# Cross-attention over a context: the loop's work regrouped in pairs of heads, with one block of extra work in each slot

## The chip, the cores and the metric

One core of one Trainium2 chip. The time is that of one execution on the device in microseconds. The kernel before took 811.86 us, the median of 3 runs (808.72 to 812.77).

## The reference

Inputs are x of 4 x 256 x 256 and a context of 4 x 64 x 256, in fp32. Two layers follow each other: layer 0 (attention over the context without projections, then a quantised feed-forward), and layer 1, which is first an attention with projections, and then a transformer block with its own attention and a mixture of four experts. The change is in layer 1's first attention. Its weights are wq (256 x 2048, 16 heads of 128), wk, wv for the rows of x and wk_ctx, wv_ctx for the context (256 x 512, 4 key heads; each serves 4 query heads), and wo (2048 x 256). In short:

```
q, k = rms_norm(h @ wq), rms_norm([ctx @ wk_ctx, h @ wk])    # per head; h is the layer norm of x
q, k = rope(q), rope(k of h)                                 # the context's keys stay unrotated
p    = softmax(q k^T / sqrt(128), causal over the rows of h, the 64 context keys always seen)
x    = x + (p v) @ wo
```

Every fp32 product that matters is made from fp16 pairs (a high part and the remainder) in three matmuls, `PASSES` at L34.

## The kernel before

The program has five parts, one after another, each ended by a barrier. The third, `layer1_ctx_attention` (L775), is the one changed: 16 groups n (4 batches by 4 key heads) of 4 query heads j. A slot is the work of one head k = 4n + j. Each engine has its own list of instructions, written out by hand in its `slots` function, and executes it in order; semaphores join the lists. There is no planner.

In a slot before the change, PE does the score of head k+1 (L889, into bank 2: an identity matmul puts the causal mask into the bank, then three passes over 64 + 128 and 320 keys), turns the probabilities of head k (L910), turns the queries of head k+2 (L880, bank 1), makes the output product of head k-1 (L937, bank 5), projects one head of the next group's queries (L866, banks 0 and 4) and does attention of head k (L923, bank 7). The keys and values of the next group (L841, bank 6, three blocks of 128: values part 1, keys part 0) come in slots 0 and 1, and the keys' turn (L859, also bank 6) in slot 2.
ACT copies high parts (`prob_hi` L1052, `q_hi` L1029, `k_hi` L1013, `v_hi` L1003, `out_hi` L1068), squares the queries with sums (`q_squares` L1018), takes the exponential from PSUM (`exponent` L1035), normalises 192 of 512 columns (`prob_norm` L1045), and splits a piece of the next part's weights (`piece_hi` L1058, which waits in slot 0 for all four loads of its group). `group_out` (L1074) copies a finished group's output.
DVE takes row maxima (`row_max` L1174), makes the bias of the exponential from them and the query's inverse norm (L1182), makes low parts (`prob_lo`, `q_lo`, `k_lo`, `v_lo`, `out_lo`), rotates queries from PSUM (`q_rope` L1158) and keys (`k_rows` L1138), and normalises the other 320 columns (`row_inv` L1184).
POOL adds the two RoPE terms (`rope_sum` L1287, `k_sum` L1281), makes inverse norms as a power (`q_inv` L1274, `k_inv` L1268), adds a group's output to x (`residual` L1293) and makes the low part of the weight piece (`split_piece` L1300). SP loads four weight pieces a group once the four before are split (L834).

## Time and profile before

| what | value |
|---|---|
| median of the runs | 811.86 us |
| the profiled execution | 816.58 us, of which the span of its instructions is 814.7 |
| PE busy | 686.1 us (84%) |
| DVE busy | 624.3 us (77%) |
| ACT busy | 565.9 us (69%) |
| POOL busy | 528.6 us (65%) |
| this part's loop | about 90 to 418 us of the span |

Busy times are shares of the whole span with five parts of unlike limits; the rows further down are of the part changed. Line numbers are those of the kernel before.

### The profile page before, as it was taken

Reading aid. Unit: us, or ns where it says so; the run is one execution under the profiler, and the core shown is the slowest. Engines: PE = TensorE matmul, PEld = TensorE weight load, DVE = VectorE, ACT = ScalarE, POOL = GpSimd, SP = SyncE. Lnnn points to the kernel's source line nnn. Section 1 sums busy time; section 2 is a strip of 40 time slices with the busy share of each in tenths; the row PEclk is TensorE's granted clock in tenths of the full one; section 3 lists DMA queues with packets and bytes.
Section 4 is the critical chain, followed back from the end, with each engine's and each line's share of the span. In section 5 each row is a group of like instructions: output and inputs, shape, how many; then the busy total and the mean of one; then the engine's idle time right before and its main releaser. Section 6 shows DMA issues by size and latency. Waiting matters only on the chain. (4 is left out here: it accounts for less than half of the span.)

```text
span 814.7 us, 20739 instructions
## 1 busy us (share of the span) xinstructions
PE 686.1 (84%) x6837; PEld 577.6 (71%) x6837; DVE 624.3 (77%) x1795; ACT 565.9 (69%) x1719; POOL 528.6 (65%) x672
## 2 busy tenths in 40 slices
PE   3545899989999999999756899999999999984797
PEld 2424677777777777777544798999999999973365
DVE  5987788888888888888767667676767667666577
ACT  6942788878888788888632777777777777773623
POOL 2662567767777777777645777777777777763323
PEclk9655999999999999999977999999999999997889
DMA  9301010011001000000121000000000000000000
GB/s 318 112 0 33 2 27 28 27 29 28 28 28 28 28 28 28 27 27 28 28 61 57 7 9 8 9 8 14 8 8 8 8 8 8 8 9 26 1 27 27
DMA packets 32503, 24.48 MB, mean 30 GB/s; under 512 B 6800, under 2 KB 30480, under 8 KB 31888
## 3 DMA queue, kind: packets, MB, share of 16 engines
q1 hardware_dynamic: 32400, 23.17, 9.6%
q8 instruction: 57, 0.93, 0.5%
q14 instruction: 46, 0.38, 0.1%
HBM read 22.11 MB, written 1.05 MB: 28 GB/s over the span
## 5 line engine op out<-in xcount | busy, mean ns | idle before, releaser
L1753 POOL TENSOR_TENSOR rope_a<-rope_a,rope_b 128x512 f32<-128x512 f32 x64 | 81.5, 1273 | 61.2 <-DVE rope_b L1641 61.0
L1428 PE MATMUL ps<-w_fqkv,hT 128*128 128x256 f16 x768 | 95.7, 275 | 1.5 <-DVE hT L247 1.5
L1746 POOL TENSOR_TENSOR rope_a<-qk_raw,tab_cos 128x512 f32<-128x512 f32 x64 | 83.0, 1297 | 13.0 <-DVE qk_raw L1631 11.8
L1041 ACT ACTIVATE prob<-ps,exp_bias,small 128x192 f32<-128x192 f32 (+1 forms) x128 | 71.1, 560 | 20.3 <-DVE exp_bias L1182 16.8
L1428 PEld LDWEIGHTS ps<-w_fqkv,hT 128*128 128x128 f16 x768 | 76.0, 99 | 10.6 <-DVE hT L247 1.9
L1658 DVE CUSTOM_DVE_ANT_0 prob<-ps,mask 128x128 f32<-128x128 f32 (+1 forms) x128 | 40.4, 353 | 53.8 <-PE ps L1476 49.9
L1291 POOL TENSOR_TENSOR rope_b<-rope_b 128x256 f32<-128x256 f32 x64 | 46.5, 726 | 51.5 <-DVE rope_b L1166 51.5
L932 PE MATMUL ps<-probT,vpair 128*128 128x128 f16 (+1 forms) x768 | 64.8, 235 | 17.3 <-DVE probT L1199 16.8
L932 PEld LDWEIGHTS ps<-probT,vpair 128*128 128x128 f16 x768 | 52.4, 98 | 27.7 <-DVE probT L1199 25.3
L1648 DVE TENSOR_TENSOR qkT<-ps,qkT 128x512 f16<-128x512 f32 x64 | 44.2, 691 | 27.3 <-ACT qkT L1552 27.3
L1568 ACT ACTIVATE prob<-prob,inv_sum 128x128 f32<-128x128 f32 (+1 forms) x128 | 51.3, 447 | 18.6 <-DVE inv_sum L1667 18.6
L1552 ACT ACTIVATE qkT<-ps 128x512 f16<-128x512 f32 x64 | 38.2, 597 | 32.7 <-PE ps L1455 32.7
L1559 ACT ACTIVATE prob<-prob,neg_max 128x128 f32<-128x128 f32 (+1 forms) x128 | 56.4, 444 | 3.1 <-DVE neg_max L1658 3.1
L905 PE MATMUL ps<-kT,qkT 128*128 128x128 f16 (+2 forms) x576 | 57.0, 239 | 0.0
L874 PE MATMUL ps<-w_xq_moe,hT 128*128 128x128 f16 x768 | 54.3, 221 | 0.0
L1441 PE MATMUL ps<-w_fqkv,hT 128*128 128x256 f16 x384 | 53.7, 277 | 0.0
L945 PE MATMUL ps<-w_xo,oT 128*128 128x256 f16 x384 | 52.5, 273 | 1.0 <-DVE oT L1205 0.9
L1498 PE MATMUL ps<-w_fo,oT 128*128 128x256 f16 x384 | 52.4, 273 | 1.1 <-DVE oT L1672 1.1
L1631 DVE SCALAR_TENSOR_TENSOR qk_raw<-w_xkv,ps 128x512 f32<-128x512 f32 x64 | 43.9, 687 | 11.5 <-PE ps L1428 7.1
L1485 PE MATMUL ps<-probT,vpair 128*128 128x256 f32 (+1 forms) x256 | 52.5, 328 | 0.0
L1641 DVE TENSOR_TENSOR rope_b<-qk_raw,tab_sin 128x512 f32<-128x512 f32 x64 | 49.7, 777 | 0.1
L920 PE MATMUL ps<-const,prob 128*128 128x128 f32 x256 | 40.5, 281 | 10.9 <-ACT prob L1049 10.3
(231 smaller groups left out, 2110.1 us busy)
## 6 DMA issues: line engine op xcount, KB each, us to landing
w_fo<-in_L_xattn_wq SPq DMA_DIRECT2D x2, 1024.0 KB, 9.6
w_fo<-in_L_xattn_wo SPq DMA_DIRECT2D x2, 1024.0 KB, 5.3
piece<-in_L_ffn_wq SPq DMA_DIRECT2D x16, 128.0 KB, 2.2
piece<-in_L_ffn_wk SPq DMA_DIRECT2D x16, 128.0 KB, 2.3
piece<-in_L_ffn_wv SPq DMA_DIRECT2D x16, 128.0 KB, 2.4
piece<-in_L_ffn_wo SPq DMA_DIRECT2D x16, 128.0 KB, 2.3
piece<-in_L_ffn_we SPq DMA_DIRECT2D x32, 64.0 KB, 1.9
x<-in_x SPq DMA_DIRECT2D x2, 512.0 KB, 6.2
```

Of the source, the lines that this page charges most:

```text
L874: last = nc.tensor.matmul(q_rows[j % 2][:, P * t:P * t + P], hT[:, a, c, bass.ds(b * S + t * P, P)], m.w_xq[:, w, c, bass.ds(h * HD, HD)], ...
L905: last = nc.tensor.matmul(bank(2, at, at + width), m.qkT[:, j % 2, a, P * t:P * t + P], m.kT[:, n % 2, w, k0:k0 + width], start=False, sto ...
L932: last = nc.tensor.matmul(ps_o[:, o0:o0 + w_], m.vpair[:, n % 2, a, t], m.probT[:, j % 2, w, p0:p0 + w_], start=(t == 2 and i == 0), stop= ...
L945: last = nc.tensor.matmul(bank(5, 256 * t, 256 * t + 256), m.oT[:, j % 2, a, P * t:P * t + P], m.w_xo[:, w, h], start=(j == 0 and i == 0 a ...
L1041: nc.scalar.activation(m.prob[:, j % 2, a0:a1], bank(2, a0, a1), ACT.Exp, bias=m.exp_bias[:, j % 2, t:t + 1], scale=rq[:, j, t:t + 1], acc ...
L1428: last = nc.tensor.matmul(bank(j % 2, 256 * t, 256 * t + 256), hT[:, a, c, bass.ds(b * S + t * P, P)], m.w_fqkv[:, w, c, 0:2, bass.ds(h * ...
L1441: last = nc.tensor.matmul(bank(2, 256 * t, 256 * t + 256), hT[:, a, c, bass.ds(b * S + t * P, P)], m.w_fqkv[:, w, c, 2, bass.ds(h * HD, 2 ...
L1485: last = nc.tensor.matmul(bank(7, o0, o0 + w_), vbuf[j // 2][:, t, j % 2], probT[:, j % 2, p0:p0 + w_], start=(t == 0), stop=(t == 1), ski ...
L1498: last = nc.tensor.matmul(bank(6, 256 * t, 256 * t + 256), m.oT[:, j % 2, a, P * t:P * t + P], m.w_fo[:, w, h], start=(j == 0 and i == 0 a ...
L1559: nc.scalar.activation(m.prob[:, j % 2, a0:a1], m.prob[:, j % 2, a0:a1], ACT.Exp, scale=-1.0, bias=m.neg_max[:, j % 2, t:t + 1], accum_out ...
L1746: nc.gpsimd.tensor_tensor(m.rope_a[:, j % 2], qk_raw[j % 2], m.tab_cos[:].rearrange("p t k d -> p t (k d)"), ALU.mult).then_inc(s["ra"], 1)
L1753: nc.gpsimd.tensor_tensor(m.rope_a[:, j % 2], m.rope_a[:, j % 2], m.rope_b[:, j % 2], ALU.add).then_inc(s["rope"], 1)
```

## The change

- Queries are projected, squared, rotated and turned in pairs of heads: 256 columns a matmul, 512 columns an operation. The sums of squares are no longer taken by ACT's accumulator but by a new DVE reduce (`q_sum`).
- The keys and the first half of the queries of group n+2 are projected in slot 3 of group n; `k_turn` goes to bank 1, where the queries are turned too, with four transposes, and `kT` has 448 columns, so that a score is three passes over one run of 192 and one of 320 columns.
- The mask is no longer put in by PE. `row_max` adds it from SBUF in a reducing add that writes the masked scores to `prob`; the exponential reads them there. ACT does the whole normalisation.
- Each slot has one block of extra work, attention runs one head behind the slot and the output product two.
- Each weight piece has its own load semaphore, and is loaded when its predecessor in the same buffer is split.
- The mask is built by POOL at the start of this part and no longer in the next one; two bf16 casts in the first part go.

```diff
-    kT = sb("kT", [P, 2, 2, 320], F16)
+    kT = sb("kT", [P, 2, 2, 448], F16)
...
-    q_rows = [bank(0, 0, 256), bank(4, 0, 256)]
+    q_rows = [bank(0), bank(4)]
     ps_pT = bank(3)
     ps_o = bank(7, 0, 256)
+    s_mask = sem("x1_mask")
+    halves_of_scores = ((0, 192), (192, 512))
...
+    qa = [m.rope_b[:, p].rearrange("p t (h d) -> p (t h) d", h=2) for p in range(2)]
+    qb = m.qk_raw[:, 1].rearrange("p t (h d) -> p (t h) d", h=2)
+    squares = kwork[:, 768:1280]
...
+        for i, k in enumerate(("wq", "wk", "wv", "wo")):
+            done(sp, s["wlo"], 4 * n + i - 3)
+            if i < 3:
+                sp.dma_start(m.piece[:, i].rearrange("p (c d) -> p c d", c=C),
+                             wf[k][:, :, bass.ds(n * HD, HD)]).then_inc(s[f"load{i}"], 16)
+            else:
+                sp.dma_start(m.piece[:, 3], wf_o[:, n]).then_inc(s[f"load{i}"], 16)
...
-            done(pe, s["khi"], n)
-            done(pe, s["klo"], n)
+            done(pe, s["vlo"], 3 * n)
...
-        pe.wait_ge(s["vlo"], 3 * n + 3)
-        for t in range(3):
-            last = nc.tensor.transpose(bank(6, P * t, P * t + P), k_a[:, t], m.ident)
+        done(pe, s["qhi"], 2 * n)
+        done(pe, s["qlo"], 2 * n)
+        for t, at in ((0, 128), (1, 64), (1, 256), (2, 384)):
+            last = nc.tensor.transpose(bank(1, at, at + P), k_a[:, t], m.ident)
...
+    def q_project(n, jp, t):
+        b, h = n // G, (n % G) * G + 2 * jp
+        kp = 2 * n + jp
+        if t == 0:
+            done(pe, s["ra"], kp - 1)
+            done(pe, s["rb"], kp - 1)
+        for c in range(C):
+            for i, (a, w) in enumerate(PASSES):
+                last = nc.tensor.matmul(q_rows[jp][:, 256 * t:256 * t + 256],
+                                        hT[:, a, c, bass.ds(b * S + t * P, P)],
+                                        m.w_xq[:, w, c, bass.ds(h * HD, 2 * HD)],
+                                        start=(c == 0 and i == 0), stop=(c == C - 1 and i == 2))
+        if t == 1:
+            last.then_inc(s["q"], 1)
+    def q_turn(n, jp):
+        kp = 2 * n + jp
+        pe.wait_ge(s["rope"], kp + 1)
+        pe.wait_ge(s["khi"], n + 1)
+        pe.wait_ge(s["klo"], n + 1)
+        done(pe, s["qhi"], kp)
+        done(pe, s["qlo"], kp)
+        for hp in range(2):
+            for t in range(2):
+                at = 256 * hp + P * t
+                last = nc.tensor.transpose(bank(1, at, at + P), qa[jp][:, 2 * t + hp], m.ident)
         last.then_inc(s["qT"], 1)
...
+        if j % 2 == 0:
+            pe.wait_ge(s["qlo"], 2 * n + j // 2 + 1)
+            pe.wait_ge(s["qhi"], 2 * n + j // 2 + 1)
         if j == 0:
             pe.wait_ge(s["klo"], n + 1)
             pe.wait_ge(s["khi"], n + 1)
-        done(pe, s["exp"], 2 * k)
         done(pe, s["max"], 2 * k)
-        for t, diagonal, spans in ((0, 0, ((0, 64, 128), (128, 0, 64))), (1, 384, ((192, 0, 320),))):
-
-            nc.tensor.matmul(bank(2, diagonal, diagonal + P), m.ident_bf[:], m.causal_bf[:],
-                             start=True, stop=False, skip_group_check=True)
+        for t, (a0, a1) in enumerate(halves_of_scores):
+            q0 = 256 * (j % 2) + P * t
             for i, (a, w) in enumerate(PASSES):
-                for at, k0, width in spans:
-                    last = nc.tensor.matmul(bank(2, at, at + width), m.qkT[:, j % 2, a, P * t:P * t + P],
-                                            m.kT[:, n % 2, w, k0:k0 + width], start=False, stop=(i == 2),
-                                            skip_group_check=True)
+                last = nc.tensor.matmul(bank(2, a0, a1), m.qkT[:, j // 2, a, q0:q0 + P],
+                                        m.kT[:, n % 2, w, P * t:P * t + a1 - a0], start=(i == 0), stop=(i == 2),
+                                        skip_group_check=True)
         last.then_inc(s["score"], 1)
...
+        pe.wait_ge(s["norm"], 2 * k + 2)
...
@@ PE, attend @@
+        if j == 0:
+            pe.wait_ge(s["vlo"], 3 * n + 3)
...
@@ PE, slots @@
+    def slots(n):
+        more = n + 1 < N
         for j in range(4):
+            k = 4 * n + j
+            if more or j < 3:
+                score((k + 1) // 4, (k + 1) % 4)
             prob_turn(n, j)
+            if j == 0 and more:
+                q_project(n + 1, 0, 1)
+            if j == 0:
+                q_turn(n, 1)
+            if j == 0 and more:
+                q_project(n + 1, 1, 0)
+            if j == 1 and more:
                 kv_project(n + 1, 1)
                 k_turn(n + 1)
+            if j == 2 and more:
+                q_project(n + 1, 1, 1)
+                q_turn(n + 1, 0)
+            if j == 3 and n + 2 < N:
+                kv_project(n + 2, 0)
+                q_project(n + 2, 0, 0)
+            if k >= 1:
+                attend((k - 1) // 4, (k - 1) % 4)
+            if k >= 2:
+                out_project((k - 2) // 4, (k - 2) % 4)
...
     pe.wait_ge(ln["lo"], 2)
     kv_project(0, 0)
+    q_project(0, 0, 0)
+    q_project(0, 0, 1)
     kv_project(0, 1)
+    q_project(0, 1, 0)
+    q_project(0, 1, 1)
+    k_turn(0)
+    kv_project(1, 0)
     pe.wait_ge(ln["lo"], 4)
+    q_project(1, 0, 0)
...
@@ ACT @@
+    def q_squares(n, jp):
+        kp = 2 * n + jp
+        act.wait_ge(s["q"], kp + 1)
+        done(act, s["sqs"], kp)
+        nc.scalar.activation(squares, q_rows[jp], ACT.Square, scale=MEAN_SQ).then_inc(s["sq"], 1)
+    def q_hi(n, jp):
+        kp = 2 * n + jp
+        act.wait_ge(s["qT"], kp + 1)
+        done(act, s["score"], 2 * kp - 2)
+        nc.scalar.activation(m.qkT[:, jp, 0], bank(1), ACT.Copy).then_inc(s["qhi"], 1)
...
-        for t, (a0, a1) in enumerate(((0, 192), (192, 512))):
-            nc.scalar.activation(m.prob[:, j % 2, a0:a1], bank(2, a0, a1), ACT.Exp,
+        for t, (a0, a1) in enumerate(halves_of_scores):
+            nc.scalar.activation(m.prob[:, j % 2, a0:a1], m.prob[:, j % 2, a0:a1], ACT.Exp,
...
-        nc.scalar.activation(m.prob[:, j % 2, 0:192], m.prob[:, j % 2, 0:192], ACT.Copy,
-                             scale=m.inv_sum[:, j % 2, 0:1]).then_inc(s["norm0"], 1)
+        for t, (a0, a1) in enumerate(halves_of_scores):
+            nc.scalar.activation(m.prob[:, j % 2, a0:a1], m.prob[:, j % 2, a0:a1], ACT.Copy,
+                                 scale=m.inv_sum[:, j % 2, t:t + 1]).then_inc(s["norm"], 1)
...
@@ ACT, slots @@
+    def slots(n):
+        more = n + 1 < N
         for j in range(4):
+            k = 4 * n + j
+            if k >= 2:
+                out_hi((k - 2) // 4, (k - 2) % 4)
+            if j == 2 and n >= 1:
                 group_out(n - 1)
             piece_hi(n, j)
+            prob_hi(n, j)
+            if more or j < 3:
+                exponent((k + 1) // 4, (k + 1) % 4)
+            if j == 0:
+                q_hi(n, 1)
+            if j == 1 and more:
+                k_hi(n + 1)
+            if j == 2 and more:
+                q_hi(n + 1, 0)
+            if j == 3 and more:
+                q_squares(n + 1, 1)
+            if more or j < 3:
+                prob_norm((k + 1) // 4, (k + 1) % 4)
+            if j == 0 and more:
+                q_squares(n + 1, 0)
+            if j == 1 and more:
+                v_hi(n + 1)
+            if j == 3 and n + 2 < N:
+                k_squares(n + 2)
...
@@ DVE @@
+    def q_rope(n, jp):
+        kp = 2 * n + jp
+        rows = q_rows[jp].rearrange("p (t d) -> p t d", t=4)
+        dve.wait_ge(s["sq"], kp + 1)
+        done(dve, s["qT"], kp - 1)
+        done(dve, s["rope"], kp)
+        nc.vector.tensor_tensor(qa[jp], rows, tabq_cos, ALU.mult).then_inc(s["ra"], 1)
+        nc.vector.tensor_tensor(halves(qb), swap_halves(rows), halves(tabq_sin), ALU.mult).then_inc(s["rb"], 1)
+    def q_sum(n, jp):
+        kp = 2 * n + jp
+        dve.wait_ge(s["sq"], kp + 1)
+        done(dve, s["exp"], 4 * kp - 4)
+        sums = rq[:, 2 * jp:2 * jp + 2].rearrange("p h t -> p t h")
+        nc.vector.tensor_reduce(sums, squares.rearrange("p (t h d) -> p t h d", t=2, h=2), AX.X,
+                                ALU.add).then_inc(s["sqs"], 1)
+    def q_lo(n, jp):
+        kp = 2 * n + jp
+        dve.wait_ge(s["qhi"], kp + 1)
+        nc.vector.tensor_tensor(m.qkT[:, jp, 1], bank(1), m.qkT[:, jp, 0],
                                 ALU.subtract).then_inc(s["qlo"], 1)
     def row_max(n, j):
         k = 4 * n + j
         dve.wait_ge(s["score"], k + 1)
-        for t, (a0, a1) in enumerate(((0, 192), (192, 512))):
-            nc.vector.tensor_reduce(m.neg_max[:, j % 2, t:t + 1], bank(2, a0, a1), AX.X, ALU.max,
-                                    negate=True).then_inc(s["max"], 1)
+        done(dve, s["pT"], k - 1)
+        nc.vector.memset(m.max_gate[:], 0.0)
+        for t, (a0, a1) in enumerate(halves_of_scores):
+            nc.vector.tensor_tensor_reduce(m.prob[:, j % 2, a0:a1], bank(2, a0, a1), m.mask[:, a0:a1], 1.0, -3e38,
+                                           ALU.add, ALU.max,
+                                           m.neg_max[:, j % 2, t:t + 1]).then_inc(s["max"], 1)
         dve.wait_ge(s["max"], 2 * k + 2)
-        dve.wait_ge(s["rq"], k + 1)
-        nc.vector.tensor_tensor(m.exp_bias[:, j % 2], m.neg_max[:, j % 2], rq[:, j], ALU.mult).then_inc(s["bias"], 1)
+        dve.wait_ge(s["rq"], 2 * n + j // 2 + 1)
+        nc.vector.scalar_tensor_tensor(out=m.exp_bias[:, j % 2], in0=m.neg_max[:, j % 2], scalar=-1.0,
+                                       in1=rq[:, j], op0=ALU.mult, op1=ALU.mult).then_inc(s["bias"], 1)
...
@@ DVE, slots @@
+    def slots(n):
+        more = n + 1 < N
         for j in range(4):
+            k = 4 * n + j
+            if more or j < 3:
+                row_max((k + 1) // 4, (k + 1) % 4)
+            if k >= 2:
+                out_lo((k - 2) // 4, (k - 2) % 4)
             prob_lo(n, j)
+            if more or j < 3:
+                row_inv((k + 1) // 4, (k + 1) % 4)
+            if j == 0:
+                q_lo(n, 1)
+            if j == 0 and more:
+                k_rows(n + 1)
+            if j == 1 and more:
+                q_rope(n + 1, 0)
                 k_lo(n + 1)
+            if j == 2 and more:
+                q_sum(n + 1, 0)
                 v_lo(n + 1)
+                q_lo(n + 1, 0)
+            if j == 3 and more:
+                q_rope(n + 1, 1)
+                q_sum(n + 1, 1)
...
@@ POOL, slots @@
+    def slots(n):
+        more = n + 1 < N
         for j in range(4):
+            if j == 0 and more:
                 k_inv(n + 1)
+            if j == 2 and n >= 1:
                 residual(n - 1)
             split_piece(n, j)
+            if j == 0 and more:
+                k_sum(n + 1)
+            if j == 1 and more:
+                rope_sum(n + 1, 0)
+            if j == 2 and more:
+                q_inv(n + 1, 0)
+            if j == 3 and more:
+                rope_sum(n + 1, 1)
+                q_inv(n + 1, 1)
...
```

## Rows read from the trace of the kernel before

**Rows 1.** Stretch: length; busy us (count) of PE, PEld, DVE, ACT, POOL; clock; DMA
```profile
114.60:401.40 286.80, 257.68 (x3146) 213.56 (x3145) 252.04 (x742) 229.46 (x875) 205.78 (x335) 1.00 0.10 28
```

**Rows 2.** One line's instructions, `group_out`: min/median/max ns, first and last start
```profile
L1078 ACT ACTIVATE qk_raw<-ps x16: 587/604/607, 114.6 to 416.9; 128x512 f32<-128x512 f32 x16
```

**Rows 3.** Waits of DVE, 110 to 400 us: total us, times, longest
```profile
DVE oT L1205 <- ACT oT L1072: 15.4, 56, 0.5
DVE qkT L1171 <- ACT qkT L1033: 14.1, 15, 0.9
...
```

**Rows 4.** Timeline of DVE, one slot: start us, length us, instruction [idle before]
```profile
207.87 0.74 DVE L1178 TENSOR_REDUCE neg_max<-ps 128x1 f32<-128x192 f32 x2
208.65 0.54 DVE L1182 TENSOR_TENSOR exp_bias<-neg_max,small 128x2 f32<-128x2 f32 x1
209.11 0.68 DVE L1199 TENSOR_TENSOR probT<-ps,probT 128x512 f16<-128x512 f32 x1
...
210.05 0.41 DVE L1165 TENSOR_TENSOR rope_b<-ps,tab_cos 128x256 f32<-128x256 f32 x1
...
210.71 0.15 DVE L1189 RECIPROCAL inv_sum<-row_sum 128x2 f32<-128x2 f32 x1
210.89 0.55 DVE L1192 TENSOR_SCALAR_CACHE_REDUCE prob<-prob,inv_sum 128x320 f32<-128x320 f32 x1
...
211.65 0.42 DVE L1205 TENSOR_TENSOR oT<-ps,oT 128x256 f16<-128x256 f32 x1 [0.20 <-ACT oT L1072]
211.99 0.35 DVE L1178 TENSOR_REDUCE neg_max<-ps 128x1 f32<-128x192 f32 x1
```

**Rows 5.** Timeline of POOL in the same slot
```profile
208.45 0.73 POOL L1314 TENSOR_TENSOR xn<-piece,ws_row 128x256 f32<-128x256 f32 x1
```

**Rows 6.** One line's instructions, the bias of the exponential: min/median/max ns
```profile
L1182 DVE TENSOR_TENSOR exp_bias<-neg_max,small x64: 160/538/682, 87.5 to 409.7; 128x2 f32<-128x2 f32 x64
```

**Rows 7.** Timeline of ACT, a slot 1: exponential, values, normalisation, turned probabilities
```profile
199.37 0.51 ACT L1041 ACTIVATE prob<-ps,exp_bias,small 128x192 f32<-128x192 f32 x1
...
200.36 0.21 ACT L1041 ACTIVATION_READ_ACCUMULATOR prob<-ps,exp_bias,small 128x1 f32 x1
200.45 0.56 ACT L1008 ACTIVATE vpair<-ps 64x128 f16<-64x128 f32 x2
...
201.32 0.45 ACT L1049 ACTIVATE prob<-prob,inv_sum 128x192 f32<-128x192 f32 x1
...
202.74 0.61 ACT L1056 ACTIVATE probT<-ps 128x512 f16<-128x512 f32 x1
```

**Rows 8.** Timeline of DVE: `v_lo` and `k_rows`, each to the next maxima
```profile
202.41 0.60 DVE L1131 SCALAR_TENSOR_TENSOR vpair<-ps,vpair 64x128 f16<-64x128 f32 x2
...
203.38 0.75 DVE L1178 TENSOR_REDUCE neg_max<-ps 128x1 f32<-128x192 f32 x2
...
217.15 0.86 DVE L1144 SCALAR_TENSOR_TENSOR xn<-ps,small,rope_a 128x128 f32<-128x128 f32 x3
...
218.44 0.75 DVE L1178 TENSOR_REDUCE neg_max<-ps 128x1 f32<-128x192 f32 x2
```

**Rows 9.** One line's instructions, the next part's reducing adds of the mask
```profile
L1658 DVE CUSTOM_DVE_ANT_0 prob<-ps,mask x128: 285/355/422, 446.7 to 733.8; 128x128 f32<-128x128 f32 x64, 128x256 f32<-128x256 f32 x64
```

**Rows 10.** Timeline of PE: a score's first matmul, and the next work after it
```profile
210.69 0.22 PE L901 MATMUL ps<-causal_bf,ident_bf 128*128 128x128 bf16 x1
...
211.55 0.30 PE L920 MATMUL ps<-const,prob 128*128 128x128 f32 x1
```

**Rows 11.** The page's costliest groups: busy us, mean ns | idle before
```profile
L1753 POOL TENSOR_TENSOR rope_a<-rope_a,rope_b 128x512 f32<-128x512 f32 x64 | 81.5, 1273 | 61.2 <-DVE rope_b L1641 61.0
```

**Rows 12.** Timeline, last group: maxima of DVE, weight piece on ACT
```profile
396.72 0.74 DVE L1178 TENSOR_REDUCE neg_max<-ps 128x1 f32<-128x192 f32 x2
...
404.02 0.42 ACT L1066 ACTIVATE w_fqkv<-piece 128x256 f16<-128x256 f32 x1 [2.03 <-DMA piece<-in_L_ffn_wo]
```

**Rows 13.** Timeline of DVE, start of the loop: first and second maxima
```profile
86.70 0.74 DVE L1178 TENSOR_REDUCE neg_max<-ps 128x1 f32<-128x192 f32 x2
...
90.10 0.36 DVE L1178 TENSOR_REDUCE neg_max<-ps 128x1 f32<-128x192 f32 x1 [0.44 <-PE ps L905]
```

More of the change, by code:

```diff
@@ L880, in q_turn @@
-            def q_turn(n, j):
-                k = 4 * n + j
-                pe.wait_ge(s["rope"], k + 1)
-                done(pe, s["qhi"], k)
-                done(pe, s["qlo"], k)
-                for t in range(2):
-                    last = nc.tensor.transpose(bank(1, P * t, P * t + P), qa[j % 2][:, t], m.ident)
+            def q_project(n, jp, t):
[12 more added lines that the diff above has]
+                    last.then_inc(s["q"], 1)
@@ L1058, in piece_hi @@
             def piece_hi(n, j):
[L1060 to L1061 removed]
+                act.wait_ge(s[f"load{j}"], 16 * (n + 1))
                 if j < 3:
@@ L1109, in _ @@
             q_squares(0, 1)
+            k_hi(0)
             q_hi(0, 0)
-            k_hi(0)
-            q_squares(0, 2)
-            q_hi(0, 1)
+            k_squares(1)
             exponent(0, 0)
             prob_norm(0, 0)
-            q_squares(0, 3)
-            slots(0, True, False)
-            for n in range(1, N - 1):
-                slots(n, False, False)
-            slots(N - 1, False, True)
+            for n in range(N):
+                slots(n)
+            out_hi(N - 1, 2)
+            out_hi(N - 1, 3)
             group_out(N - 1)
@@ L1245, in _ @@
             nc.vector.tensor_scalar(tabk_cos[:, 0], norm_w[:, 1], 1.0 / WS, None, ALU.mult).then_inc(s_tab, 1)
-            dve.wait_ge(s_tab, 7)
+            dve.wait_ge(s_tab, 10)
             k_rows(0)
             q_rope(0, 0)
+            q_sum(0, 0)
             v_lo(0)
             q_rope(0, 1)
+            q_sum(0, 1)
+            k_lo(0)
             q_lo(0, 0)
-            k_lo(0)
-            q_rope(0, 2)
-            q_lo(0, 1)
+            dve.wait_ge(s_mask, 3)
             row_max(0, 0)
             row_inv(0, 0)
-            slots(0, True, False)
-            for n in range(1, N - 1):
-                slots(n, False, False)
-            slots(N - 1, False, True)
+            for n in range(N):
+                slots(n)
+            out_lo(N - 1, 2)
+            out_lo(N - 1, 3)
             dve.wait_ge(s["x"], N - G + 1)
@@ L1338, in _ @@
             k_sum(0)
+            rope_sum(0, 0)
             q_inv(0, 0)
-            rope_sum(0, 0)
+            rope_sum(0, 1)
             q_inv(0, 1)
-            rope_sum(0, 1)
-            q_inv(0, 2)
-            rope_sum(0, 2)
-            slots(0, True, False)
-            for n in range(1, N - 1):
-                slots(n, False, False)
-            slots(N - 1, False, True)
+            for n in range(N):
+                slots(n)
             residual(N - 1)
```

201 lines of the change are left out of this document (35 added, 166 removed).

## The prediction

> **What bounds the kernel now.** I read the busy time by stretch first, then the waits of the context loop, then one slot (the work of one head) in order of time. The reader sees in the first view that of 286.8 us, over which the granted clock is full, PE is busy 257.7, DVE 252.0, ACT 229.5 and POOL 205.8 [rows 1]. This stretch runs from the first `group_out` at 114.6 to the fifteenth [rows 1, 2], so it is 14 groups of 20.49 us, and the last group follows. No engine is alone the bound: DVE and PE each lack some 10%, so the loop is a chain that hops between them.
>
> The waits name the gaps: DVE sits idle for ACT's copy of the attended values (15.4 us, 56 times) and for ACT's copy of the turned queries (14.1 us, 15 times), about 2.1 us a group [rows 3]. The slot in order of time shows the rest: row maxima at 207.87, bias at 208.65, the probabilities' low part at 209.11, RoPE at 210.05, the reciprocal at 210.71, a 0.20 wait, the output's low part, and the next maxima at 211.99: 4.12 us [rows 4]. A DVE instruction hands over about 0.08 us before its shown end. Four slots without that wait (15.7), the output waits of 0.275 each (15.4 by 56, so 1.1), `v_lo` (202.41 to 203.38, 0.97), `k_rows` (217.15 to 218.44, 1.29), a `k_lo` of some 0.4 and the query waits (14.1 by 14 groups, 1.0) make 20.4 of the 20.49 [rows 3, 4, 8]. So this way of walking accounts for the kernel before, and I use it for the new order.
>
> **The change, part by part.** R is the start of `row_max` in a slot.
>
> DVE. `row_max` is now a memset and two reducing adds of 192 and 320 columns that also write the scores to `prob`. Such pairs take 285 ns at 128 and 422 ns at 256 columns [rows 9], 1.07 ns a column, so about 0.35 and 0.49 less the hand-over: 0.78, the same as the two reduces of 0.74 [rows 4]. Bounds 0.7 to 1.0. The normalisation of 320 columns (from 210.89, 0.55 and a read behind it) leaves DVE. RoPE and the query's low part go in pairs: an op of 512 columns costs 0.60 (0.68 less 0.08) for two of 0.33 (0.41 less 0.08) [rows 4], 0.4 saved a group. New is `q_sum`: two reduces of 192 and 320 columns take 0.74, so one of 512 costs at most 0.68, I take 0.60, twice a group. `k_lo` has 448 columns instead of 320, 0.52. DVE's work falls to about 16.7 us a group.
>
> ACT. The normalisation is now two activations, 0.80 instead of 0.36 a slot (192 columns take 0.45; 512 take 0.61 in the copy at 202.74, so 320 some 0.54; less hand-overs of 0.10 each) [rows 7]. The eight squares with their accumulator reads become two of 512, 0.50 each (as 202.74, 0.61 less 0.10) [rows 7]. The exponential reads SBUF instead of PSUM; I keep its 1.08 from 199.37 to 200.45, and 1.20 to the end of the second read at 200.57 [rows 7]; bounds 1.0 and 1.3.
>
> PE. A score has 6 matmuls instead of 11: now 0.86 from 210.69 to 211.55 [rows 10]; in columns 1536 against 1792, so 0.71, and 0.83 to its modelled end. With a fourth key transpose PE's work is some 17 us a group. Each slot has one extra block: no slot asks PE for more than 4.5.
>
> POOL. RoPE sums are 512 wide, 1.27 each [rows 11], two a group for four of about 0.7; the powers are two, of 4 columns, about 1.0.
>
> SP. Each piece is loaded as soon as its own split is done, and ACT and POOL wait for that piece alone. No queue is in front of it but its own earlier pieces. The waits on piece loads go; in the steady stretch they cost nothing, as DVE sets the pace.
>
> **Walking a slot of the new order.** DVE does `row_max` (0.78), the bias (x until ACT can start), then `out_lo` and `prob_lo` (0.34 + 0.60) under ACT's exponential (1.20), then `row_inv` (0.13 with latency), then the slot's extras. The exponential is the longer, so extras start at R + 2.11 + x. The old slot hid that 1.2 under the query's RoPE; now the RoPE stands behind it.
> Slot 0: extras `q_lo`, `k_rows`. `q_lo` waits for ACT's copy that is queued behind the exponential, 0.36 late. 2.11 + x + 0.36 + 0.60 + 1.29 = 4.36 + x.
> Slot 1: RoPE 1.20 and `k_lo` 0.52. But ACT is late for slot 2: from one exponential to the next it has 1.08, `k_hi` 0.44, norms 0.80, `v_hi` 0.87, `out_hi` 0.26, `group_out` 0.50, piece 0.31, `prob_hi` 0.48, in all 4.74 [rows 7, 12]. So from R of slot 1 to slot 2's exponential 0.78 + x + 4.74 = 5.52 + x, more than DVE's own 4.61 + 2x.
> Slot 2: 1.33 from the exponential's start to the extras `q_sum` 0.60, `v_lo` 0.97, `q_lo` 0.60. Then a new wait: the score of the next group's head 0, which is the first thing of slot 3, needs this last `q_lo`, and DVE's next instruction needs the score: 0.08 + 0.04 + 0.83 + 0.04, 1.0 of idle DVE. In all 4.50.
> Slot 3: RoPE waits 0.36 for the squares behind the exponential; 2.11 + x + 0.36 + 1.20 + 0.60 = 4.27 + x.
> Sum: 4.36 + 5.52 + 4.50 + 4.27 = 18.65 + 3x.
>
> What x is: the bias op took 160 ns at least and 682 at most, median 538 [rows 6]. The row at 208.65 ends at 209.19, and the POOL op that began at 208.45 ends at 209.18 [rows 4, 5]: the bias, whose two inputs are in SBUF, finishes when POOL does. So x is 0.20 with POOL idle or between ops and 0.57 at the median. In my walk POOL's wide sums end near the bias in slots 0, 1 and 2 and POOL waits in slot 3; between 0.20 and 0.57 I take 0.37. Group: 19.76 us, against 20.49; 0.73 saved in each of 15 groups, 11.0. Ends: 19.25 and 20.36, or 18.6 and 2.0 us.
>
> The Trainium skill ("SBUF — State Buffer", section "SBUF: two separate sides") has a rule for this: a DVE op with two SBUF inputs and a GpSimd op that reads SBUF take a shared port pair as a lock for the whole instruction. By that rule, the trace agrees, and it speaks against the change, which keeps the bias such an op and makes POOL's ops longer.
>
> **Ends of the loop.** At the end, from `row_max` at 396.72 to the last `group_out` at 416.9 the kernel takes 20.2 us, with 2.03 of ACT waiting for a piece load [rows 2, 12], after which DVE and PE idle. In the new order that wait goes, and attention and output lag behind: slot 0 2.11 + x + 0.36 + 0.60, slot 1 about 3.7 (PE), then 8.2 from the last maxima to `group_out`: 15.5, so 4.6 saved; bounds 2 and 6. At the start the keys' copies out of the query bank must be done before the first queries are turned, and whole pairs come first: I find the first maxima 3.0 later, and the second ones 2.6 after them instead of 3.40 [rows 13]. That is 2.1 lost; bounds 1 and 5. The mask, built by POOL at the start of this part instead of the next one, and the two casts dropped in the first part lie beside other work: nothing, at most 1 us gained.
>
> Total: 11.0 + 4.6 - 2.1 = 13.5 us saved. The profiled execution took 816.58 (span 814.7 and 1.9 around it): 803.1. It lies 0.6% above the median of 811.86, so at the median 798.4.
>
> **Rivals.**
> A, the engines' floor: if exponentials from SBUF were shorter and the one-slot lag hid the rest, only PE's 17 and some waits would stay, 17.5 a group: 15 x 3.0 + 2.5, 47 saved, 765 us. For it: the lower busy sums. Against: 18.65 even with x at nothing is a chain of dependences. 0.10.
> B, no change: waits of 0.2 a slot that I overlook (DVE on `prob_hi`, PE on a turn) eat the gain: 20.6 a group, 15 x 0.1 lost and 2.5 gained, 811 us. For it: ACT and PE have under 0.4 us of slack in slots 1 and 2. 0.15.
> C, slower: POOL's 1.27 us sums [rows 11] hold up the bias. In slots 0 and 2 the sum starts when the RoPE ends, at the end of the DVE slot before, and ends 0.8 after R, just where the bias starts; if it drifts later by half a microsecond, x is 0.9 in three slots: 21.35 a group, 0.86 x 15 = 12.9 lost less 2.5, 822 us. It decides from x = 0.67 on, which is the longest bias seen now [rows 6]. Against: DVE paces POOL, so both move together. 0.17. This is also what the skill's rule would do here.
>
> **Numbers.** My forecast (x 0.20 to 0.57, 791 to 807) has 0.58. A measurement of this kernel can't tell less than 0.5%, about 4 us, from no change. Faster: A, all but a little of the forecast and a third of B, 0.70; same 0.14; slower, C less its mild end, 0.16. The range leaves out A and the outer part of C: 782 to 815.
>
> **What would show it.** `group_out` every 19.8 us (19.2 to 20.4); DVE idle about 1.0 for PE's score once a group, 0.3 to 0.4 for ACT in two slots, and a short idle before `row_inv` in each; ACT without idle from slot 1's exponential to slot 2's; no wait of ACT on piece loads; the bias's mean near 0.37. A bias mean over 0.67, or POOL late for `k_rows`, would prove C; groups under 18.6 would break the chain.

## The result, and the profile after

The changed kernel takes 815.12 us (median of 15 runs, 813.36 to 816.13) against 811.38 for the kernel before beside it (808.27 to 813.0): the ratio is 1.0047, 95% interval 1.0036 to 1.0058. A slight loss, where 13.5 us of gain were forecast. The kernel before took 811.38 us beside this measurement and 813.3 to 815.3 beside the experiments further down, so times of different measurements are compared by their ratios to it.

Groups are told here by the starts of their row maxima. The loop runs from the maxima at 92.21 us to the last group's at 399.99, then to the last `group_out`:

| us | before | after | forecast of after |
|---|---|---|---|
| second maxima | 90.10 | 92.21 | +2.1 |
| fifteen groups | 306.62 | 307.78 | 11.0 less |
| last group's maxima to last `group_out` | 20.15 | 18.07 | 15.5 |
| behind it, to the end of the span | 397.87 | 395.54 | the same |
| span | 814.7 | 813.6 | 801.2 |

Before's profiled execution (816.58) lay 5 us above its median; after's (815.38) lies on its own. So the two profiles differ by 1.2 us in after's favour, the medians by 3.7 in before's. What comes behind the loop differs by 2.3 us, and can't be put down to the change: over all the profiles of this document it takes from 394.3 to 397.9 us.

The groups of after are of two kinds. Five of fifteen (the 4th, 7th, 8th, 12th and 15th) take 19.67 us; nine take 20.86 to 20.96 and the first 21.04. The stretches of one of each in the profile after (length; busy us and count of PE, its weight loads, DVE, ACT, POOL; granted clock; DMA):

```profile
155.09:174.76 19.67, 17.27 (x190) 15.31 (x189) 15.73 (x54) 16.88 (x52) 13.15 (x19) 1.00 0.10 28
174.76:195.71 20.95, 18.31 (x183) 16.03 (x181) 15.89 (x54) 17.24 (x52) 13.97 (x19) 0.92 0.10 27
```

PE is busy one microsecond longer in the second with seven matmuls fewer on record; what differs is the clock. Stretches ahead of, at and behind the first score of the next group, first of a short group (226.00 on), then of a long one:

```profile
226.00:230.70 4.70, 2.47 (x25) 1.82 (x23) 3.66 (x11) 4.20 (x12) 4.43 (x7) 1.00 0.06 16
230.70:233.00 2.30, 2.23 (x30) 2.14 (x31) 1.33 (x9) 0.93 (x2) 1.18 (x2) 1.00 0.12 34
369.00:373.50 4.50, 2.29 (x24) 1.78 (x22) 3.47 (x11) 4.02 (x12) 4.22 (x7) 1.00 0.07 19
373.50:376.00 2.50, 2.41 (x13) 2.06 (x14) 0.90 (x8) 0.06 (x1) 1.20 (x2) 0.51 0.11 26
376.00:379.00 3.00, 3.00 (x38) 2.88 (x36) 2.04 (x6) 3.00 (x9) 0.00 (x0) 0.84 0.14 43
```

And the timeline of PE after, the same two places (start us, length us, instruction [idle before]):

```profile
230.76 0.83 PE L904 MATMUL ps<-kT,qkT 128*128 128x192 f16 x6 [2.17 <-DVE qkT L1185]
231.43 0.60 PE L917 MATMUL ps<-const,prob 128*128 128x128 f32 x4
...
373.59 1.46 PE L904 MATMUL ps<-kT,qkT 128*128 128x192 f16 x6 [2.17 <-DVE qkT L1185]
374.84 1.06 PE L917 MATMUL ps<-const,prob 128*128 128x128 f32 x4
375.69 0.85 PE L850 MATMUL ps<-w_xkv,ctxT 128*128 128x128 f16 x6
```

The idle is the same, 2.17 us, and the same thing ends it, `q_lo` (L1185, the query's low part). In one group the matmuls behind it run at full speed (2.4 GHz), in the other the six of the score take 1.46 us for 0.83, at half of it (1.2 GHz): the granted clock is 0.51 in the 2.5 us behind the idle and 0.84 in the 3 us behind those. The first group has a fall of its own: behind an idle of 2.05 us, at 91.2, PE's clock is 0.50 from 95 to 97 us. DVE shows what stands ahead of `q_lo` (timeline of DVE after, the long group, slot 2 to slot 3):

```profile
371.20 0.17 DVE L1207 RECIPROCAL inv_sum<-row_sum 128x2 f32<-128x2 f32 x1 [0.46 <-ACT prob L1044]
371.28 0.68 DVE L1179 TENSOR_REDUCE small<-xn 128x4 f32<-128x512 f32 x1
371.88 0.60 DVE L1137 SCALAR_TENSOR_TENSOR vpair<-ps,vpair 64x128 f16<-64x128 f32 x2
372.51 0.42 DVE L1140 SCALAR_TENSOR_TENSOR vpair<-ps,vpair 128x256 f16<-128x256 f32 x1
372.85 0.68 DVE L1185 TENSOR_TENSOR qkT<-ps,qkT 128x512 f16<-128x512 f32 x1
375.10 0.35 DVE L1195 CUSTOM_DVE_ANT_0 prob<-ps,mask 128x192 f32<-128x192 f32 x1 [1.57 <-issue]
```

`v_lo`, the values' low part (371.88 to 372.85), is wanted by nobody soon, `q_lo` by the score that everything waits for. DVE then idles 1.57 us here, 0.93 where the clock holds. The waits after, 110 to 400 us (total us, times, longest), beside those of [rows 3]:

```profile
PE ps L904 <- DVE qkT L1185: 30.1, 14, 2.2
DVE inv_sum L1207 <- ACT prob L1044: 24.8, 57, 0.5
DVE prob L1195 <- issue: 21.2, 23, 1.6
```

ACT has no wait for a DMA left. And the bias, the answer to [rows 6] (min/median/max ns):

```profile
L1200 DVE SCALAR_TENSOR_TENSOR exp_bias<-neg_max,small x64: 160/161/925, 90.4 to 409.0; 128x2 f32<-128x2 f32 x64
```

Its median fell from 538 to 161.

### The profile page after: what moved, and what is told of

Read it like the earlier page. It is cut to its first block and busy times, and to the rows that moved or that the text cites. A ratio compares the mean times of both kernels' runs of the same rounds, so it can differ in the third digit from the quotient of the medians.

```text
span 813.6 us, 18822 instructions
## 1 busy us (share of the span) xinstructions
PE 677.7 (83%) x6149; PEld 581.3 (71%) x6149; DVE 592.0 (73%) x1796; ACT 575.5 (71%) x1527; POOL 507.7 (62%) x576
## 5 line engine op out<-in xcount | busy, mean ns | idle before, releaser
L1315 POOL TENSOR_TENSOR rope_b<-rope_b,qk_raw 128x512 f32<-128x512 f32 x32 | 40.7, 1272 | 89.4 <-DVE qk_raw L1172 89.4
L904 PE MATMUL ps<-kT,qkT 128*128 128x192 f16 (+1 forms) x384 | 56.8, 287 | 32.5 <-DVE qkT L1185 32.5
L1044 ACT ACTIVATE prob<-prob,exp_bias,small 128x192 f32<-128x192 f32 (+1 forms) x128 | 75.9, 597 | 8.1 <-DVE exp_bias L1200 8.1
L1060 ACT ACTIVATE probT<-ps 128x512 f16<-128x512 f32 x64 | 38.4, 600 | 46.6 <-PE ps L917 46.6
L1195 DVE CUSTOM_DVE_ANT_0 prob<-ps,mask 128x192 f32<-128x192 f32 (+1 forms) x128 | 48.9, 419 | 24.3 <-issue 24.3
L904 PEld LDWEIGHTS ps<-kT,qkT 128*128 128x128 f16 x384 | 33.5, 101 | 43.6 <-DVE qkT L1185 39.1
L1594 ACT ACTIVATE prob<-prob,inv_sum 128x128 f32<-128x128 f32 (+1 forms) x128 | 51.2, 447 | 18.1 <-DVE inv_sum L1693 18.1
L931 PEld LDWEIGHTS ps<-probT,vpair 128*128 128x128 f16 x768 | 55.8, 98 | 8.7 <-issue 5.6
L1053 ACT ACTIVATE prob<-prob,inv_sum 128x192 f32<-128x192 f32 (+1 forms) x128 | 57.7, 502 | 0.7 <-DVE inv_sum L1207 0.7
L871 PE MATMUL ps<-w_xq_moe,hT 128*128 128x256 f16 x384 | 56.1, 287 | 0.0
```

Source lines behind the costliest of these rows:

```text
L871: last = nc.tensor.matmul(q_rows[jp][:, 256 * t:256 * t + 256], hT[:, a, c, bass.ds(b * S + t * P, P)], m.w_xq[:, w, c, bass.ds(h * HD, 2 ...
L904: last = nc.tensor.matmul(bank(2, a0, a1), m.qkT[:, j // 2, a, q0:q0 + P], m.kT[:, n % 2, w, P * t:P * t + a1 - a0], start=(i == 0), stop= ...
L931: last = nc.tensor.matmul(ps_o[:, o0:o0 + w_], m.vpair[:, n % 2, a, t], m.probT[:, j % 2, w, p0:p0 + w_], start=(t == 2 and i == 0), stop= ...
L1044: nc.scalar.activation(m.prob[:, j % 2, a0:a1], m.prob[:, j % 2, a0:a1], ACT.Exp, bias=m.exp_bias[:, j % 2, t:t + 1], scale=rq[:, j, t:t + 1],
L1053: nc.scalar.activation(m.prob[:, j % 2, a0:a1], m.prob[:, j % 2, a0:a1], ACT.Copy, scale=m.inv_sum[:, j % 2, t:t + 1]).then_inc(s["norm"], 1)
```

## The experiments

**The kernel before, again.** To see how firm its own profile is.

> The kernel before, once more, for a second profile. The first one ran 816.6 us, above all 15 timed runs (808.3 to 813.0), with 2.03 us of ACT waiting for a weight piece in the last group. If that wait is chance, this profile lies at 808 to 813, its groups still take 20.2 to 20.6 us, and the last group is some 2 to 4 us shorter. If the wait belongs to the kernel, it is there again.

Measured: one execution of 813.29 us; a first group of 19.33 (as in the first profile), the others 20.04 to 20.97, most often 20.55 to 20.57, and the load wait of the last group again (2.29 us), with 14 such waits, 9.1 us in all, in the groups before it. The wait is a trait of this kernel, not of one execution.

**Keep PE busy over the idle.**

```
                     if k >= 2:
                         out_project((k - 2) // 4, (k - 2) % 4)
+                    if j == 2 and more:
+                        pe.wait_ge(s["max"], 2 * (k + 2))
+                        for i in range(12):
+                            nc.tensor.matmul(bank(2, 0, 256), hT[:, 0, 0, 0:P], m.w_xq[:, 0, 0, 0:256],
+                                             start=True, stop=True, skip_group_check=True)
 
             m.ln_turn(pe, ln, tiles, 0)
```

> The changed kernel, with 12 idle matmuls of 256 columns (about 1.3 us of PE work into bank 2, overwritten by the next score) behind the output product in slot 2, where PE idles 2.17 us. Nothing else is changed: the score still waits for the low part of the query. Clock theory (the 2.17 us of idle PE lowers the granted clock in 9 of 15 groups and costs 1.28 us each time): all groups take 19.67 us, granted clock 1.00 in the loop, about 11.5 us less than the changed kernel, 803 to 805 us. Rival (the 1.28 us is a wait for POOL, a load or another engine): no gain, 815 us, groups still of two lengths.

Measured: 805.26 us, ratio 0.9897 (0.9875 to 0.9919). All groups but the first (20.44) take 19.67 to 19.69, and the loop 295.95 us, against 307.78 of after and 306.62 of before. The stretch from 110 to 390 us, of the kernel after:

```profile
110.00:390.00 280.00, 247.39 (x2527) 218.05 (x2524) 216.85 (x727) 233.80 (x702) 182.31 (x245) 0.95 0.10 28
```

and of this kernel:

```profile
110.00:390.00 280.00, 258.86 (x2757) 227.24 (x2756) 224.08 (x755) 242.39 (x725) 190.04 (x255) 1.00 0.10 28
```

PE does useless work and the kernel is 10 us faster by its time, 12 by the ratios (1.0047 to 0.9897). That isolates the clock: with nothing else changed, each long group behind the filler becomes a short one, which makes 11.2 of the 11.8 us that the loop lost. The other 0.6 is the first group's, whose fall came ahead of the first filler. It was absent in this run, and in the one with the loads undone too, which has no filler: that part is chance. The loop is 10.7 us shorter than before, where 11.0 were forecast.

**Shorten the idle instead: `q_lo` ahead of `v_lo`.**

```
                     if j == 2 and more:
                         q_sum(n + 1, 0)
-                        v_lo(n + 1)
                         q_lo(n + 1, 0)
+                        v_lo(n + 1)
```

> The changed kernel, with DVE's v_lo and q_lo exchanged in slot 2, so that the next group's first score runs beside v_lo (0.97 us). Order theory: the 0.93 us of DVE idle before slot 3's row_max goes, PE's idle falls from 2.17 to about 1.2 us, the granted clock stays at 1.00; groups of 18.7 to 18.9 us instead of 19.67 and 20.95, 15 x 1.6 = 24 us less than the changed kernel, 788 to 794 us. Rival (the loop is held elsewhere, by ACT in slot 2): the idle moves to another wait and the gain is under 5 us.

Measured: 794.70 us, ratio 0.9771 (0.9750 to 0.9791); groups 19.06, after a first of 19.82. The idle ahead of the score is now (waits of PE, 110 to 390 us):

```profile
PE ps L904 <- DVE qkT L1185: 17.0, 15, 1.2
```

The clock held in every group but the fifteenth (19.80), where it fell behind an idle of 1.40 us that follows the one of 1.21, and not in the other groups, which have only the latter:

```profile
373.61 0.83 PE L904 MATMUL ps<-kT,qkT 128*128 128x192 f16 x6 [1.21 <-DVE qkT L1185]
374.28 0.60 PE L917 MATMUL ps<-const,prob 128*128 128x128 f32 x4
376.28 1.76 PE L931 MATMUL ps<-probT,vpair 128*128 128x256 f16 x12 [1.40 <-DVE oT L1218]
```

Against a short group, slot 2 lost 0.97 us, as expected; slot 3 got 0.35 longer, which wasn't. There the bias now begins inside a POOL op (timelines of DVE and POOL in this kernel):

```profile
222.65 0.52 DVE L1200 SCALAR_TENSOR_TENSOR exp_bias<-neg_max,small 128x2 f32<-128x2 f32 x1
...
222.48 0.67 POOL L1340 TENSOR_TENSOR w_fo<-xn,w_fo 128x256 f16<-128x256 f32 x1
```

and ends with it, at 223.17 against 223.15.

**The loads alone, in the old order.** The kernel before with a semaphore for each piece, as in the change, and nothing else of it.

```
                 for i, k in enumerate(("wq", "wk", "wv", "wo")):
+                    done(sp, s["wlo"], 4 * n + i - 3)            # SP: each piece when its own split is done
                     sp.dma_start(...).then_inc(s[f"load{i}"], 16)
                 ...
-                sp.wait_ge(s["wlo"], 4 * n)
                 ...
-                if j == 0:
-                    act.wait_ge(s["load"], 64 * (n + 1))
+                act.wait_ge(s[f"load{j}"], 16 * (n + 1))         # and POOL likewise
```

> The kernel before, with one part of the change alone: each weight piece has its own semaphore and is loaded when its predecessor is split. If the piece waits cost nothing, as the prediction said of the steady stretch, the time is that of the kernel before, 811 within 2 us. If ACT's waits for loads (6 times 1 us, and 2 us in the last group of the profile) hold the chain, 2 to 5 us less.

Measured: 806.46 us, ratio 0.9911 (0.9893 to 0.9930); groups 20.07 (two of 20.60) instead of 20.55, the last slots [5.16, 3.89] instead of [5.15, 7.08]. This part alone gains some 7 us in the old order. So the rest of the change, as it stood, cost some 9 us against this kernel by the times (815.12 to 806.46) and 11 by the ratios.

**The loads undone, in the new order.** The kernel after with one semaphore for the four pieces again: the diff above, turned round.

> The kernel after with one part of the change undone: the four piece loads of a head group share one semaphore again, are issued together once the split of the last piece is done, and the first piece of a group waits for all four. The prediction priced this part at nothing in the steady stretch and at 2.0 us at the end. e3_before_loads gained some 7 us by this part alone in the old order. Theory A (the load is late by about the same in the new order, where the first piece again stands ahead of the turn's copy and the exponential of slot 0): ScalarE waits 0.6-1 us for the load in slot 0 of each group, the group 20.5 us becomes 21.0-21.6, the last group 2 us longer, the time 822-832. Theory B (DVE sets the pace of slot 0 here and the wait is hidden, as the prediction had it): groups as in after, only the end about 2 us longer, 815-818.

Measured: 814.04 us (10 runs) beside 815.32 of before, ratio 0.9975 (0.9955 to 0.9995). Waits of ACT, 110 to 400 us:

```profile
ACT w_fqkv L1068 <- DMA piece<-in_L_ffn_wo: 3.6, 4, 1.0
```

Four waits come back, where the two profiles of the old order had 6 and 14 (6.0 and 9.1 us); three groups have a slot 0 of 5.38 to 5.50 instead of 4.70. But these groups kept their clock, and it fell behind `q_lo` in seven groups instead of nine (six take 20.90 to 20.96, the last 20.57). The end, 18.07 us, is that of after: in the new order the load isn't late there. The part of the change that gained 7 us in the old order gains nothing in the new one, whose order by itself already makes fewer loads late. By the ratios, whose intervals don't meet (after's is 1.0036 to 1.0058), the kernel is even some 6 us faster without it; by the times, 1. The median granted clock over the whole span is 0.930 in these ten runs and 0.924 in after's fifteen, so fewer falls of the clock stand beside the waits that came back. That one causes the other isn't shown.

**The group's output out of the way.** On the order of `q_lo` first, ACT's `group_out` moved from ahead of slot 2's piece to behind its exponential, POOL's residual behind the split.

```
-                    if j == 2 and n >= 1:
-                        group_out(n - 1)
                     piece_hi(n, j)
                     ...
                         exponent((k + 1) // 4, (k + 1) % 4)
+                    if j == 2 and n >= 1:
+                        group_out(n - 1)
```

> The kernel of e2 (q_lo ahead of v_lo), with group_out on ACT moved from the head of slot 2 to behind its exponential, and POOL's residual behind the weight piece of slot 2. ACT theory (slot 2 starts late because ACT's list from slot 1's exponential to slot 2's is 4.74 us long): DVE's 0.47 of idle before prob_lo goes, slot 2 takes 4.8 instead of 5.24 us, groups about 18.6, some 6 us less than e2, 787 to 790. Rival (the port or PE hold the slot): the gain is under 2 us, and the residual, which now runs later, lengthens the bias in slot 3.

Measured: 789.66 us, ratio 0.9719 (0.9695 to 0.9742), groups 18.73 with slots [4.70, 4.16, 5.06, 4.81]. **This version beats both kernels**, by 2.8% and (ratio to ratio) 3.3%, and is the best of all that ran.

**Extras under the exponential.** On top of that, the keys' sine products, the first RoPE product and `q_sum` moved ahead of `row_inv` in slots 0, 1 and 2, to fill the 0.4 us in which DVE waits for the exponential.

```
+                    if j == 0 and more:
+                        k_sin(n + 1)                  # was in the extras, in k_rows
+                    if j == 1 and more:
+                        q_rope(n + 1, 0, (0,))        # the cosine product
+                    if j == 2 and more:
+                        q_sum(n + 1, 0)
                     if more or j < 3:
                         row_inv((k + 1) // 4, (k + 1) % 4)
```

> The kernel of e4, with a piece of DVE's extra work ahead of row_inv, where DVE idles 0.41 us in each slot for ACT's exponential: the two k_sin operations in slot 0, the first RoPE product in slot 1, q_sum in slot 2. Chain theory: three of the four idles go (and 0.3 in slot 0, where q_lo no longer waits for ACT), 1.2 us a group, 15 x 1.2 = 18 us less than e4, 768 to 773, unless PE (about 17.0 us of work a group) is met first, which would leave 775 to 780. Rival (ACT's normalisation, now later, takes over): under 3 us of gain, PE idle before the turned probabilities.

Measured: 806.20 us, ratio 0.9919 (0.9892 to 0.9946): 16.5 us slower than without. Timeline of DVE in slot 0, and of POOL beside it:

```profile
214.15 0.61 DVE L1162 SCALAR_TENSOR_TENSOR xn<-ps,small,rope_a 128x128 f32<-128x128 f32 x2 [1.38 <-POOL small L1310]
214.68 0.15 DVE L1217 RECIPROCAL inv_sum<-row_sum 128x2 f32<-128x2 f32 x1
...
210.50 1.27 POOL L1330 TENSOR_TENSOR rope_b<-rope_b,qk_raw 128x512 f32<-128x512 f32 x1 [2.53 <-DVE qk_raw L1182]
211.72 0.20 POOL L1316 TENSOR_TENSOR small<-small 128x4 f32<-128x4 f32 x1
212.00 1.02 POOL L1318 TENSOR_TENSOR small<-small,neg_half 128x4 f32<-128x4 f32 x1
212.99 0.19 POOL L1308 TENSOR_TENSOR small<-small 128x3 f32<-128x3 f32 x1
213.26 0.85 POOL L1310 TENSOR_TENSOR small<-small,neg_half 128x3 f32<-128x3 f32 x1
```

The sine products, moved here to fill a wait, themselves wait 1.38 us for the keys' norms, last in POOL's chain, and with them the reciprocal and all behind it. Slot 0 grew from 4.70 to 5.48, slot 2 from 5.06 to 5.43.

**The keys' norms earlier.** The same with POOL's `k_inv(n + 2)` in slot 3, ahead of the second `q_inv`, and ACT's `q_hi` ahead of `group_out`.

```
-                    if j == 0 and more:
-                        k_inv(n + 1)
                     split_piece(n, j)
                     ...
                         rope_sum(n + 1, 1)
+                        if n + 2 < N:
+                            k_inv(n + 2)
                         q_inv(n + 1, 1)
```

> The order of e5_fill_row_inv with two edits: GpSimd's pow for the keys' norms (pow of three columns) moved out of slot 0 into slot 3 of the group before, between the RoPE sum and the pow of the second pair; and ScalarE in slot 2 takes the hi cast of the turned pair ahead of the group's output. Theory A (e5 lost its time because VectorE's sine products stood waiting 1.38 us a group for that pow, and the norms and everything behind them with it): slot 0 falls from 5.48 us to about 4.3, slot 2 from 5.43 to about 4.9, the group from 19.90 to 18.1-18.3, the time from 806.2 to about 778-784. Theory B (the fills ahead of the reciprocal lose by themselves: they hold up the reciprocal, so the norms, the transposes and the next slot, and the wait for the pow only took the place of that): the group stays at 19.2-19.9 and the time at 795-806.

Measured: 792.65 us, ratio 0.9753 (0.9723 to 0.9783); groups 18.97, slots [4.44, 4.03, 5.20, 5.30]. DVE's wait for the keys' norms is gone, slot 0 falls from 5.48 to 4.44, and 13.6 of the 16.5 us are back: theory A in kind, but the group expected of it (18.1 to 18.3) was too good. The two edits weren't run apart; slot 2, where the second one acts, fell by 0.23. Against the best order slots 0 and 1 gain 0.26 and 0.13, slots 2 and 3 pay 0.14 and 0.49: in slot 3 the bias waits 0.27 for POOL's pow and then lasts 0.62. The fills are no gain even so.

**The bias without the second SBUF input.** The lengthened bias was tried four times: on before, on the order with fills, on that with early norms, and on the best order. The edit is the same in kind (on before the single operation is a `tensor_tensor`):

```
-nc.vector.scalar_tensor_tensor(out=exp_bias[:, j % 2], in0=neg_max[:, j % 2], scalar=-1.0, in1=rq[:, j], ...)
+for t in range(2):      # one SBUF operand of one column, and a scalar a row
+    last = nc.vector.tensor_scalar(exp_bias[:, j % 2, t:t+1], neg_max[:, j % 2, t:t+1], rq[:, j, t:t+1], -1.0, ...)
```

> The kernel before, with the bias of the exponential made by two DVE operations of one column with one SBUF tensor and a per-row scalar each, instead of one operation with two SBUF tensors. Port theory (the 0.54 us of the bias is a wait for POOL's instruction to release a port): each of the two takes 0.1 to 0.2 us, the bias is ready some 0.3 us sooner in most slots, the plain slot of 4.12 shrinks to 3.8 to 3.95, and the kernel takes 10 to 18 us less, 793 to 801. Rival (it waits for the inverse norm that POOL makes, or for the maxima): the same time as before within 2 us.

Measured on before: 806.70 us, ratio 0.9932 (0.9908 to 0.9957). The timelines of DVE and POOL in this kernel:

```profile
203.78 0.33 DVE L1183 TENSOR_SCALAR exp_bias<-neg_max,small 128x1 f32<-128x1 f32 x2
204.03 0.68 DVE L1202 TENSOR_TENSOR probT<-ps,probT 128x512 f16<-128x512 f32 x1
...
203.55 0.73 POOL L1317 TENSOR_TENSOR xn<-piece,ws_row 128x256 f32<-128x256 f32 x1
```

The pair begins inside the POOL op and is done after 0.25 us, before it ends; the old form ended with POOL's op [rows 4, 5]. So the form, two SBUF inputs at once, is what waits for POOL. The gain, some 6 us, was under the 10 to 18 that were expected, and over the rival's 2.

> The kernel of e5 with the bias made as in e6. Port theory: the remaining lengthened biases (0.36 us in slot 3 of e2) go, 0.3 to 0.6 us a group, 5 to 9 us less than e5. Rival: the bias is not on the longest chain any more; no change within 2 us.

Measured with the fills: 804.02 us, ratio 0.9894 (0.9861 to 0.9927), groups 19.66, 0.24 less than without. That is 2.2 us, where 5 to 9 were expected and the rival said at most 2, and the intervals of the two ratios overlap: too little to prove either.

> e8_k_inv_early with the bias as two one-column operations (one operand from SBUF and a scalar a row each) in place of one two-column operation of two operands from SBUF. If the lengthened bias is VectorE waiting for the port that GpSimd's two-operand sums hold: 0.2-0.4 us a group less than e8, 3-6 us in all. If the length was a wait for the row maxima or for the norms' pow: the same time as e8 or up to 1 us more, for the extra operation a slot.

> e4_group_out_late (queries' lo part ahead of the values', group output and residual late in slot 2) with the bias as two one-column operations, nothing else. Port theory: slots 2 and 3, where the bias began beside a GpSimd sum, fall by 0.2-0.3 us each (5.06 to about 4.85, 4.81 to about 4.5), the group from 18.73 to about 18.2, the time from 789.7 to 780-784. If the bias only waits for something that is late anyway: 788-790.

Measured: 794.64 us (groups 19.01 against 18.97) and 795.22 (19.07 against 18.73). Both expectations missed. The two operations take 0.34 us, the single one 0.16 when POOL leaves it alone, and in the best order it is held up in one slot of four, for 0.2 us. There slots 0 and 1 grow from 4.70 to 4.88 and from 4.16 to 4.34, and slots 2 and 3 win next to nothing (5.06 to 5.07, 4.81 to 4.77). The remedy is worth what the wait costs where it occurs, less 0.18 us in every slot.

## Why the prediction was wrong, step by step

**The walk of the slots: held, with errors that cancel.** A short group takes 19.67 us against 19.76. x was at its low end, about 0.20 (median of the bias 161 ns), not 0.37, which makes the walk 19.25: 4.56 for slot 0, 10.22 for slots 1 and 2, 4.47 for slot 3. Measured are 4.70, 10.37 and 4.60, each some 0.14 more; 0.1 of it is the extras' start, 2.41 behind the maxima where 2.31 follow from the prediction, as the exponential hands over after 1.18, not 1.08. The waits stand where they were forecast: DVE 0.32 late for the squares and for `q_lo`'s copy, 0.93 for the score once a group.

**The cost of PE's idle: the step that failed.** The prediction saw the new wait, "the first thing of slot 3, needs this last `q_lo`", and priced it at 1.0 us of idle DVE, taking 0.83 for the score. DVE's side came out (0.93), but it was the only one looked at. On PE's side the same wait is an idle of 2.17 us, where the longest in the loop before was 0.9 (waits of PE before, 110 to 400 us):

```profile
PE ps L932 <- DVE probT L1199: 12.3, 30, 0.9
```

Behind it the clock falls in nine of fifteen groups, at up to 1.28 us each, 11.4 in all, and the first group loses 0.6 behind its own idle: 12.0 us. The loop was forecast 11.0 shorter and came out 1.2 longer (306.62 to 307.78), so 12.2 were missing. The run with the filler gave back 11.8 in the loop, 11.2 of it behind the filler. It isn't a term that was mis-sized; there was no such term. The profile before held one case of it, in the last group: the late load leaves PE idle for 2.75 us, and then the clock is 0.50 (length; PE, weight loads, DVE, ACT, POOL; clock; DMA):

```profile
405.30:408.60 3.30, 2.90 (x23) 2.49 (x24) 1.82 (x6) 2.13 (x7) 2.39 (x4) 0.50 0.00 0
```

The twelve attention matmuls there take 1.78 us, where they take 1.00 in the loop.

**Loads "cost nothing in the steady stretch": wrong for the old order, right for the new.** With the loads mended the commonest group of the old order falls by 0.48 (20.55 to 20.07), and the loop by 5.2 us, 0.35 a group. The walk of the old slots had put this down to other things (20.4 of 20.49), so its check of the method passed by 0.3 us too much.

**The tail: 15.5 forecast, 18.07 measured.** The terms add up to 15.3 (3.44 + 3.7 + 8.2), a slip of 0.2. Two of them were too short. Slot 0 took 4.42 against 3.44: with no extras behind `q_lo`, DVE waits 0.93 for the score that needs it. And from the last maxima (408.20) to `group_out` (418.06) it took 9.86 against 8.2, of which 0.77 is one bias (timelines of DVE and POOL after):

```profile
409.01 0.93 DVE L1200 SCALAR_TENSOR_TENSOR exp_bias<-neg_max,small 128x2 f32<-128x2 f32 x1
...
408.66 1.26 POOL L1322 TENSOR_TENSOR x<-x,qk_raw 128x512 f32<-128x512 f32 x1 [3.46 <-ACT qk_raw L1081]
```

The remaining 0.9 isn't broken down. The saving of 2.03 that was put down to the load there belongs to the new order, as the run with the loads undone has the same tail.

**The prologue** held: 2.1 us later.

**The rivals.** A, the floor, fell: no group of any version went under 18.7. C, the slow one, fell: the bias got shorter, not longer, save for that one at the end. The rule of the Trainium skill ("SBUF — State Buffer", section "SBUF: two separate sides"), a lock held for the whole instruction, is borne out by ends that agree within 0.02 us (223.17 and 223.15) and by the form with one input, which is over before POOL is; but as a forecast for this change it pointed the wrong way. In the new order 19 of the 64 biases begin between two POOL ops, and 38 in the last 0.2 us of one, so there is little to wait for. And five begin well inside POOL's power (L1303), 0.49 to 0.93 us ahead of its shown end, and aren't held up at all, so not every GpSimd op shows the lock (timelines of DVE and POOL after):

```profile
196.52 0.16 DVE L1200 SCALAR_TENSOR_TENSOR exp_bias<-neg_max,small 128x2 f32<-128x2 f32 x1
...
196.28 1.02 POOL L1303 TENSOR_TENSOR small<-small,neg_half 128x4 f32<-128x4 f32 x1
```

B named the result, a group of 20.6 and 811 us, but by overlooked waits of 0.2 a slot; those weren't there. Its number is right and its cause is not.

**The base.** The difference was taken from a profile 5 us above its median. The runs of before reach from 808 to 818 us, and the profile's place in that spread goes straight into such a difference when single groups are compared (20.2 to 21.1 before, behind a first of 19.33). It doesn't change the sign.

What stays open: why behind the same 2.17 us of idle the clock fell in nine groups and held in four. (In the first and the eighth group the idle is 1.70 and 1.82, and the clock held.) The runs show only that it held where the idle was filled, and fell once, behind 1.21 and 1.40 in a row, where 1.21 was left.

## What to carry to other kernels

Price a new wait on every engine that it stops, TensorE above all: an idle of 2.2 us cost 1.3 us more in the matmuls behind it in nine groups of fifteen, and the cure was to put the one operation that ends it ahead of one that nobody awaits. A filler under a wait must itself have its inputs by then; one whose input was the last thing in another engine's chain cost 16.5 us where 18 were expected to be gained. And a part that gains alone can be worth nothing beside another that removes the same lateness, so measure parts both added to the old and taken from the new.
